# Opening stage of a decoder kernel: the Newton steps of a normalisation on another engine, and two pieces of VectorE work at other steps

### What is the reference?

```python
def _layernorm(x, axis=-1, eps=1e-05):
    m = jnp.mean(x, axis=axis, keepdims=True)
    v = jnp.var(x, axis=axis, keepdims=True)
    return (x - m) / jnp.sqrt(v + eps)
...
w = jax.nn.softmax(scores, axis=-1)
ob = jnp.einsum('...hqk,...hvd->...hqd', w, vb, precision=jax.lax.Precision.HIGHEST)
...
x = _layernorm(x + _L0_attn_ref(x, L0_attn_Wqkv, L0_attn_bqkv, L0_attn_Wout, L0_attn_bout), axis=-1)
x = _layernorm(x + _L0_xattn_ref(x, ctx_1024, mask_BxS2_bf1, L0_xattn_Wq, L0_xattn_Wk, L0_xattn_Wv, L0_xattn_Wo), axis=-1)
x = _layernorm(x + _L0_ffn_ref(x, L0_ffn_w1, L0_ffn_w3, L0_ffn_w2), axis=-1)
```

### Which lines change?

All of it lies in the opening stage; the later stages keep their code. Of the first normalisation, VectorE now ends step 4b-7 with the variance plus epsilon and the first guess of the root, GpSimd does the three Newton rounds (12 small operations on 128 x 2) at its step 4b-6, and VectorE waits for the twelfth before it scales the rows at step 4b-5. The values' bias is added by ScalarE as it copies the tile out of PSUM, and VectorE only passes the semaphore on. The output sums of unit u move from step 4u+9 to step 4u+10, and in the last eight units the second normalisation is done in three parts, at steps 4u+10, 4u+11 and 4u+12. The stage has three steps more at its end.

```diff
--- before.py
+++ after.py
@@ -54,6 +54,25 @@
         step.done(e.scalar_tensor_tensor(out=t, in0=y, scalar=-0.5, in1=y, op0=ALU.mult, op1=ALU.mult))
         step.done(e.tensor_tensor(t, t, v, ALU.mult))
         step.done(e.scalar_tensor_tensor(out=y, in0=t, scalar=1.5, in1=y, op0=ALU.add, op1=ALU.mult))
+
+
+def root_begin(step, e, var, variance, y):
+
+    step.done(e.tensor_scalar(var, variance, EPS_LN, None, ALU.add))
+    step.done(e.tensor_scalar(y.bitcast(I32), var.bitcast(I32), -0.5, RSQRT_MAGIC, ALU.mult, ALU.add))
+
+
+def root_refine(step, e, v, y, t):
+
+    for _ in range(3):
+        step.done(e.tensor_tensor(t, y, y, ALU.mult))
+        step.done(e.tensor_tensor(t, t, v, ALU.mult))
+        step.done(e.tensor_scalar(t, t, -0.5, 1.5, ALU.mult, ALU.add))
+        step.done(e.tensor_tensor(y, y, t, ALU.mult))
+
+
+ROOT_STEPS = 12
+FIRST_STEPS = 5
 
 
 NEWTON_STEPS = 10
@@ -195,7 +214,7 @@
     PASSES = ((0, 0), (0, 1), (1, 0))
     PR = 3
     PARTS = 10
-    FIRST, LAST = -9, HEADS + 9
+    FIRST, LAST = -9, HEADS + 12
     with ExitStack() as ctx:
         m = Room(nc, ctx, "s1")
         bias = m.sb("bias", [P, B, S])
@@ -248,6 +267,7 @@
         den_in, p_full, dve_steps, norm_steps = m.sem("den_in"), m.sem("p_full"), m.sem("dve_steps"), m.sem("norm_steps")
         o_full, o_hi, o_out = m.sem("o_full"), m.sem("o_hi"), m.sem("o_out")
         y_full, y_out = m.sem("y_full"), m.sem("y_out")
+        first_steps, root_steps = m.sem("first_steps"), m.sem("root_steps")
         block = ctx.enter_context(nc.Block())
 
         steps = range(FIRST, LAST + 1)
@@ -266,7 +286,7 @@
         uses[FIRST].append(("sum", 0, 0))
         order = [use for i in steps for use in uses[i]]
         a_at = {use: n for n, use in enumerate(order)}
-        hi_at = {use: n for n, use in enumerate(u for u in order if u[0] in ("p", "k", "v", "x0", "x"))}
+        hi_at = {use: n for n, use in enumerate(u for u in order if u[0] in ("p", "k", "v", "x0", "v0", "x"))}
 
         parts = {i: [] for i in steps}
         for g in range(QUARTERS):
@@ -374,10 +394,22 @@
                 pool.wait_ge(c_hi, u + 1)
                 pool.tensor_tensor(low, c_in[:, :, :], high.bitcast(F32), ALU.subtract).then_inc(c_lo, 1)
 
+            root = Steps(pool, root_steps, ROOT_STEPS)
+
+            def finish_root(b):
+
+                pool.wait_ge(first_steps, b * FIRST_STEPS + FIRST_STEPS - 1)
+                root.round(b)
+                root_refine(root, pool, w["var"][:, :], w["rstd"][:, :], w["nt"][:, :])
+                root.end()
+
             for i in steps:
                 for use in uses[i]:
                     if use[0] == "x0" and use[2] == QT - 1:
                         add_bias(use[1])
+                for b in range(B):
+                    if i == PER * b - 6:
+                        finish_root(b)
                 if (i + 3) % PER == 0 and 0 <= (i + 3) // PER < UNITS:
                     split_context((i + 3) // PER)
 
@@ -575,6 +607,13 @@
 
                         act.wait_ge(o_full, (n - 1) * 2)
                     act.copy(v[:, n % 2, 0, :, :], t.rearrange("p (k n) -> p k n", k=QT)).then_inc(a_hi, 1)
+                elif kind == "v0":
+                    if n == 0:
+                        act.wait_ge(summed, 3)
+                    else:
+
+                        act.wait_ge(a_full, a_at["y0", n - 1, QT - 1] + 1)
+                    act.activation(vT[:, :], t[:, 0:S], ACT.Identity, bias=bv_sum[:, :]).then_inc(a_hi, 1)
                 elif kind == "x0":
                     if n and q == 0:
 
@@ -639,6 +678,7 @@
         @block.vector
         def _(dve):
             norm = Steps(dve, norm_steps, LN_STEPS)
+            first = Steps(dve, first_steps, FIRST_STEPS)
 
             def low(use):
                 kind, n, q = use
@@ -657,13 +697,11 @@
                     of, to = t.rearrange("p (k n) -> p k n", k=QT), v[:, n % 2, :, :, :]
                 if kind in ("p", "k", "v"):
                     dve.tensor_tensor(to[:, 1], of, to[:, 0].bitcast(F32), ALU.subtract).then_inc(a_out, 1)
-                elif kind in ("x0", "x"):
+                elif kind in ("x0", "x", "v0"):
 
                     if at:
                         dve.wait_ge(a_out, at)
                     dve.sem_inc(a_out, 1)
-                elif kind == "v0":
-                    dve.tensor_scalar(vT[:, :], t[:, 0:S], bv_sum[:, :], None, ALU.add).then_inc(a_out, 1)
                 elif kind == "y0":
                     if q == 0:
                         dve.wait_ge(bo_in, n + 1)
@@ -676,10 +714,21 @@
 
                 xb = core.x[:, b * QT:(b + 1) * QT, :]
                 if part == 0:
-                    norm.round(turn, 1)
-                    row_statistics(core, norm, dve, xb, w)
+                    if turn < B:
+                        first.round(turn)
+                        row_statistics(core, first, dve, xb, w)
+                        root_begin(first, dve, w["var"][:, :], w["mv"][:, :, 1], w["rstd"][:, :])
+                    else:
+                        norm.round(turn - B, 1)
+                        row_statistics(core, norm, dve, xb, w)
                 elif part == 1:
-                    row_scales(norm, dve, w)
+                    if turn >= B:
+                        row_scales(norm, dve, w)
+                elif turn < B:
+
+                    dve.wait_ge(root_steps, (turn + 1) * ROOT_STEPS)
+                    scale_rows(first, dve, xb, lambda q: xb[:, q, :], w)
+                    first.end()
                 else:
                     scale_rows(norm, dve, xb, lambda q: xb[:, q, :], w)
                     norm.end()
@@ -694,13 +743,6 @@
             dve.tensor_reduce(wv_sum[:, :, :], wv_sb.rearrange("p k h d -> p k d h"), AX_X, ALU.add).then_inc(summed, 1)
             dve.tensor_reduce(bv_sum[0:SD, :], bv_sb[:, :], AX_X, ALU.add).then_inc(summed, 1)
 
-            norm_turn = [0]
-
-            def turn_of():
-                norm_turn[0] += 1
-                return norm_turn[0] - 1
-
-            turns = {}
             for i in steps:
                 if 1 <= i <= HEADS:
                     h = i - 1
@@ -734,28 +776,26 @@
                     dve.wait_ge(o_hi, pair + 1)
                     dve.tensor_tensor(oT[:, 1, two, :], o_ps[:, :].rearrange("p (h n) -> p h n", h=2),
                                       oT[:, 0, two, :].bitcast(F32), ALU.subtract).then_inc(o_out, 1)
-                u = (i - 9) // PER
-                if i >= 9 and (i - 9) % PER == 0 and u < UNITS:
+                u, part_of = (i - 10) // PER, (i - 10) % PER
+                if i >= 10 and u < UNITS:
                     b = u % B
-                    for q in range(QT):
-                        dve.wait_ge(y_full, u * QT + q + 1)
-                        xq = core.x[:, b * QT + q, :]
-                        dve.tensor_tensor(xq, y_ps[:, q, :], xq, ALU.add).then_inc(y_out, 1)
-                    if u >= UNITS - B:
-                        dve.wait_ge(y_out, (u + 1) * QT)
-                        turns["last", b] = turn_of()
-                        normalise(b, 0, turns["last", b])
-                        normalise(b, 1, turns["last", b])
-                        normalise(b, 2, turns["last", b])
+                    if part_of == 0:
+                        for q in range(QT):
+                            dve.wait_ge(y_full, u * QT + q + 1)
+                            xq = core.x[:, b * QT + q, :]
+                            dve.tensor_tensor(xq, y_ps[:, q, :], xq, ALU.add).then_inc(y_out, 1)
+                    if u >= UNITS - B and part_of < LN_PARTS:
+                        if part_of == 0:
+                            dve.wait_ge(y_out, (u + 1) * QT)
+                        normalise(b, part_of, B + b)
                 for b in range(B):
                     if i == PER * b - 7:
                         dve.wait_ge(a_out, a_at["y0", b, QT - 1] + 1)
-                        turns["first", b] = turn_of()
-                        normalise(b, 0, turns["first", b])
+                        normalise(b, 0, b)
                     if i == PER * b - 6:
-                        normalise(b, 1, turns["first", b])
+                        normalise(b, 1, b)
                     if i == PER * b - 5:
-                        normalise(b, 2, turns["first", b])
+                        normalise(b, 2, b)
                         dve.sem_inc(x_norm, 1)
                 if 0 <= i + 3 < B:
                     b = i + 3
```

### What did one profiled run look like?

The page is one execution under the profiler, slowest core; times in us unless marked ns, Lnnn a source line. Parts: engine busy times, 40 slices in busy tenths (PEclk is TensorE's granted clock), DMA queues, the critical chain, the costliest instruction groups (busy, mean ns, idle before and its releaser), DMA issues. The chain is left out here.

```text
span 2945.4 us, 46341 instructions
## 1 busy us (share of the span) xinstructions
PE 2485.6 (84%) x15730; PEld 1920.8 (65%) x15746; DVE 1820.3 (62%) x5279; ACT 1261.3 (43%) x2986; POOL 274.8 (9%) x439
## 2 busy tenths in 40 slices
PE   5788999999982999899999999995988888873664
PEld 3668999998872999566677667773655555541332
DVE  6656766767775566444445544554566666657886
ACT  2334544445433222253444444442544444436663
POOL 1111000100000000000000000002111111102220
PEclk8899999999996999999999999997999999996887
DMA  4101211212005000000000000001000000003001
GB/s 153 58 22 37 69 41 33 72 33 76 26 8 192 24 0 0 2 1 0 1 0 0 1 0 0 0 1 51 5 4 4 4 4 4 4 1 132 0 0 57
DMA packets 41152, 82.45 MB, mean 28 GB/s; under 512 B 4528, under 2 KB 17840, under 8 KB 39856
## 3 DMA queue, kind: packets, MB, share of 16 engines
q1 hardware_dynamic: 41008, 80.70, 7.8%
HBM read 72.30 MB, written 8.39 MB: 27 GB/s over the span
## 5 line engine op out<-in xcount | busy, mean ns | idle before, releaser
L1950 DVE TENSOR_REDUCE s_nmax<-s_a_ps 128x2 f32<-128x512 f32 x256 | 174.1, 686 | 196.8 <-PE s_a_ps L1732 190.1
L608 ACT ACTIVATE s_p<-s_ms,s_nmax 128x256 f32<-128x256 f32 x256 | 128.5, 503 | 171.9 <-DVE s_nmax L713 171.9
L1335 ACT ACTIVATE l_wo_w<-l_wo_w,s_nmax 128x128 f32<-128x128 f32 (+1 forms) x256 | 114.4, 447 | 199.8 <-DVE s_nmax L1431 199.0
L713 DVE CUSTOM_DVE_ANT_0 s_ms<-s_s_ps,s_bias 128x256 f32<-128x256 f32 x256 | 98.0, 420 | 162.9 <-PE s_s_ps L493 156.2
L476 PE MATMUL s_q_ps<-s_xT,s_wh 128*128 128x256 f32 x1024 | 190.5, 286 | 0.0
L1175 PE MATMUL s_s_ps<-l_wqb_w,s_lT 128*128 128x512 f32 x384 | 176.5, 599 | 16.4 <-DVE l_wo_w L1401 15.7
L874 PE MATMUL s_h_ps<-s_xh,s_t 128*128 128x256 f32 x704 | 173.1, 285 | 9.4 <-DVE s_xl L962 9.4
L1846 ACT ACTIVATE s_pT<-s_s_ps 128x512 f32<-128x512 f32 x256 | 151.6, 606 | 59.9 <-PE s_s_ps L1745 57.8
L526 PE MATMUL s_y_ps<-s_wh,s_oT 128*128 128x512 f32 x512 | 173.7, 400 | 0.0
L874 PE MATMUL s_h_ps<-s_xl,s_t 128*128 128x256 f32 x704 | 172.5, 283 | 0.0
L476 PEld LDWEIGHTS s_q_ps<-s_xT,s_wh 128*128 128x128 f32 x1024 | 166.3, 194 | 6.4 <-issue 0.8
(11 more groups left out here) (298 smaller groups left out, 6644.2 us busy)
## 6 DMA issues: line engine op xcount, KB each, us to landing
s_x_raw<-kept SPq DMA_DIRECT2D x24, 512.0 KB, 3.3
s_c_in<-in_ctx_T SPq DMA_DIRECT2D x32, 256.0 KB, 2.9
l_wqb_w<-in_l_xwq SPq DMA_DIRECT2D x4, 1024.0 KB, 7.7
l_wqb_w<-in_l_xwo SPq DMA_DIRECT2D x4, 1024.0 KB, 10.2
kept<-s_x_raw SPq DMA_DIRECT2D x8, 512.0 KB, 3.0
l_wo_w<-in_l_wo SPq DMA_DIRECT2D x1, 4096.0 KB, 15.0
s_raw<-in_l_w1T SPq DMA_DIRECT2D x2, 2048.0 KB, 9.9
s_raw<-in_l_w2T SPq DMA_DIRECT2D x2, 2048.0 KB, 21.7
```

The source lines that it names most:

```text
L608: act.activation(p[:, h % PR, q, :], ms[:, h % 2, q, :], ACT.Exp, scale=-1.0, bias=nmax[:, h % PR, q:q + 1], accum_out=den[:, h % PR, q:q ...
L713: dve.tensor_tensor_reduce(ms[:, h % 2, q, :], s_ps[:, h % 2, q * S:(q + 1) * S], bias[:, h // PER % B, :], -SCALE, 3.0e38, ALU.add, ALU.m ...
L1335: act.activation(p[:, h % PR, q, 0:(q + 1) * P], ms[:, h % 2, q, 0:(q + 1) * P], ACT.Exp, scale=-1.0, bias=nmax[:, h % PR, q:q + 1], accum ...
L1950: dve.tensor_reduce(nmax[:, g % 2, :, 2 * pair + e], a_ps[:, n % 2, :].rearrange("p (q k) -> p q k", q=QT), AX_X, ALU.max, negate=True).th ...
```

### How long did it take before?

| what | value |
|---|---|
| time, median of 3 runs | 2946.21 us (2943.34 to 2948.35) |
| the profiled execution's own time | 2947.18 us |
| span of its trace | 2945.4 us |
| TensorE busy | 2485.6 us, 84% |
| VectorE busy | 1820.3 us, 62% |
| ScalarE busy | 1261.3 us, 43% |
| GpSimd busy | 274.8 us, 9%, in 439 instructions (0.63 us each) |
| mean granted TensorE clock | 0.944 of full speed |

### What was expected?

The prediction took TensorE as the limit in the opening stage's steady part, 22.26 of 22.62 us per unit busy. Its terms, 12 + 5 + 5 - 3 = 19 us, gave 2927 us, range 2917 to 2939.

### Did it help?

| | median us | runs |
|---|---|---|
| before | 2945.31 | 5 (2943.11 to 2948.35) |
| changed | 2927.25 | 5 (2924.51 to 2927.33, and one of 3102.25) |

The account below looks back on a forecast made before the run.

Parts of the forecast that it names:

- 12 us in the late units: Units ending in the last normalisation: some 2.0 of the 3.07 us extra comes back in six units with scores, 12 us.
- 5 us at the end: Stage end: probabilities' remainder no longer stands behind the whole normalisation piece; most of TensorE's 5.3 us wait goes, 5 us.
- 5 us in the early units: VectorE step before TensorE's input transposes: Newton steps leave, output sums enter; 0.8 us in six units, 5 us.
- 3 us for the start: First batch: nothing hides GpSimd's twelve dependent operations; 7.5 us at its mean against 2.17 us, charged 3 us.
- spreading puts the piece into VectorE's slack: Last normalisation: spread over three steps, sums, statistics, Newton steps and scaling fit VectorE's slack behind the scores; 12 us.
- Value bias, forecast 0: Value bias moves between two engines that both have time there, so it changes nothing: 0 us.

### Why the time was forecast rightly, and two of its terms wrongly

The forecast, 2927 us, was met (2927.25). Its sum of 19 us was made of a gain of 12 us in the late units, 5 us at the end, 5 us in the early units, less 3 us for the start. The early units with the start gave 7 to 8 us more than forecast, the late units with the end 10 us less (7.2 us of 17). The two errors cancelled, so that the close hit was luck.

**Main cause.** The gain comes from the Newton steps' leaving VectorE in the early units. Moved to GpSimd alone, without the other parts, they give 2924.8 us against 2941.24 (ratio 0.9941, 0.9921 to 0.9961), as much as the whole change (0.9938). The later sums with the spread normalisation, alone, give 0.9996 (0.9986 to 1.0006). When VectorE did the eleven operations as well, unused, the gain was gone (2945.19 us). In the changed kernel the stage gains 9.2 us in the early units and 7.2 us in the late units and at its end: what the later sums and the spread bring there, they take away in the early units.

**Early units and start (up to step 26), forecast 5 - 3 us, measured 9.2 and 10.4 us in two profiles of the changed kernel.** The step "2.2 us of Newton steps leave VectorE's queue ahead of TensorE's wait, 1.3 us of sums enter, so 0.8 us per unit" was right on the wait: TensorE idled 4.29 us before the input transposes, and 3.33 us after the change. What failed is that a wait was priced at its length. Behind 4.29 us of idling the next two groups of matmuls took 1.69 and 1.63 us, behind 3.33 us 1.23 and 0.96 us; the unit became 1.87 us shorter, 0.96 us by the wait and 0.92 us by shorter busy time of TensorE. All six early units became 1.5 to 2.9 us shorter, 11.7 us in all; the two spans behind them became 2.9 us longer. The Trainium skill (TensorE: Matmul & The Clock Gate, section "HAM oscillation — how this bites in real kernels") says that idle gaps between matmul bursts can throw TensorE back to its lower clock. By that rule an early unit would gain more than the wait, and the trace agrees: with the Newton steps alone moved, the granted clock of this unit was 1.00 instead of 0.93, and TensorE was busy 27.31 instead of 29.70 us for the same matmuls. The charge of 3 us for the start was due to a third: from the first batch's statistics to the store of its transposed inputs it took 11.65 us instead of 10.61 (11.65 to 11.73 in the study's other kernels with the Newton steps on GpSimd, 10.61 in those without). That the store came at 32.91 instead of 33.18 us is because these statistics began 1.3 us earlier in that execution; their begin scatters from 21.3 to 22.9 us over the kernels of both kinds.

**The parts work against each other there.** Alone, the Newton steps gained 17.0 us up to step 26; with the sums a step later, 9.2 and 10.4 us. The 1.3 us of sums went into the very queue from which 2.2 us had been taken: TensorE's wait was 2.4 us without them and 3.3 us with them.

**Late units, forecast 12 us in six, measured 1.0 us in three** (2.5 us in the kernel with only the later sums and the spread). The step that failed is "spreading puts the piece into VectorE's slack". Sums and statistics, 3.1 us, now stand at step 4u+10, ahead of the queries' input remainder and the next scores, where VectorE does not idle, and the Newton steps right ahead of the scores after those; TensorE's 2.4 us wait for the query remainder went, and one of up to 1.6 us for the probabilities' transposes came. With sums and statistics left at step 4u+9, behind the output remainder, Newton steps on GpSimd and scaling at step 4u+11, a late unit took 22.7 us instead of 24.7, as long as a steady one, and the kernel 2904.28 us. The profile before had shown idle time at both of these steps, 2.9 and 3.7 us. Whether the step of the pieces alone did it, or the Newton steps' leaving VectorE would have been enough, is not shown; no run moved one without the other.

**The end, forecast 5 us.** From step 114 on the change gained 6.2 us, three late units included. The 5.3 us wait for the probabilities' remainder shrank to 0.7 us, and waits of 2.7 and 1.2 us came. Term and mechanism came out about right; how much of the 6.2 us belongs to the late units was not separated.

**Value bias, forecast 0.** Alone it gave a ratio of 1.0003 (0.9993 to 1.0013).

**Left open.** Which waits bring the clock down is not settled. It fell to 0.50 behind waits of 4.29, 2.06 and 1.55 us, and stayed at 1.00 behind waits of 3.33 and 2.41 us and behind another one of 2.06 us. Units with the same 3.3 us wait took 35.8 and 34.3 us, and two kernels with the same instructions up to step 104 differed by 2.0 us at step 26.

### What carries over to other kernels?

Look for slack by step, not by engine: sums, statistics, Newton steps and scaling cost a late unit 2.1 us from step 4u+10 on, and 0.1 us with sums and statistics one step earlier, the scaling one step earlier too, and the Newton steps on GpSimd. In one early unit 1.9 us less of TensorE's wait made the unit 4.3 us shorter, so look at TensorE's busy time and granted clock behind a wait as well as at the wait. And try each part of a change alone: here one part by itself gave as much as the whole, and another took away about 40 to 45% of its gain in the early units.

### What did the runs show of the hardware that was not expected?

Small dependent operations were cheap on GpSimd. Its timeline in the changed kernel, the first and the last of the twelve for the first batch:

```profile
23.42 0.19 POOL L68 TENSOR_TENSOR s_nt<-s_rstd 128x2 f32<-128x2 f32 x1 [9.58 <-DVE s_rstd L62]
...
26.45 0.20 POOL L71 TENSOR_TENSOR s_rstd<-s_rstd,s_nt 128x2 f32<-128x2 f32 x1
26.73 2.34 POOL L385 TENSOR_TENSOR x<-x,s_bo 128x1024 f32<-128x1024 f32 x1
```

They follow each other every 0.275 us; on VectorE they did so every 0.196 us. Over all eight batches the means of the four lines are 0.21 to 0.25 us. GpSimd's mean of 0.63 us per instruction, which the forecast had gone by, comes from larger operations: in this stage they take 0.7 to 2.4 us on average.

The two engines can hold each other up. Beside that last GpSimd operation VectorE's scaling of two rows took 3.41 us, and ended 1.0 us after it; in the late units it takes 1.00 us:

```profile
26.69 3.41 DVE L101 TENSOR_SCALAR x<-x,s_mv,s_rstd 128x512 f32<-128x512 f32 x2 [3.34 <-POOL s_rstd L71]
```

Before the change it was the small operations of the Newton steps that met it: one took 1.48 us and one 1.11 us, instead of 0.16, and each ended within 0.03 us of the GpSimd operation beside it. It goes the other way too: a 128x2 operation on GpSimd took 1.18 us beside a subtraction of 1.23 us on VectorE. The Trainium skill (GPSIMD Engine Reference, section "Specifications") says that GpSimd shares its SBUF interfaces with VectorE; the trace agrees in so far as VectorE's operations were held up while GpSimd worked on SBUF; GpSimd's large operation took its usual 2.34 us.
